# Third edge attention computed in columns with two softmax blocks; high halves of DMA-turned tiles made on GpSimd

## The edit

Layer 3 is computed in columns. A cell is a key tile j against all 1024 queries: its scores stay in the place of the exponentials, and the masked weights are the stationary operand of f32 products with the normalised nodes and a column of ones (`mix`), so nothing is turned or split. One maximum serves a whole block of cells: block 0 is cells 0 to 3, block 1 is cells 4 to 7 under the maximum of all eight. The sums of block 0 are scaled to block 1's shift (`fade`), then added and divided (`settle`). The mask is a product with the turned code after the exponential, one half of the columns on VectorE and the other on GpSimd. `minus` is no longer made in the first pass. In layer 0 GpSimd makes the high halves of all six DMA-turned tiles. The diff, cut to its core:

```diff
-MASKED_ON_PE = (0, 1, R - 1)
+FIRST_BLOCK = 4
...
-HIGH_ON_POOL = (1, 3, 5)
+HIGH_ON_POOL = CROSSED
...
-    for r in range(R - 2):
-        beside.setdefault((r + 2, "C"), []).append(("minus", r))
...
-    order += [("minus", R - 2), ("minus", R - 1)]
...
+    order += [("cells", 0, 0), on_dve, on_act, ("fill",) + t2, ("cells", 1, 0)]
+    order += [("rise", 0, 0), ("empty",) + t2, ("bend", 0, 0)] + scaled
+    return order + edge_attention()
...
+def edge_attention():
+
+    def cell(j, hf=None):
+        return [("cells", j, hf), ("rise", j, hf), ("bend", j, hf)]
+
+    def weights(j):
+        return [("spend", j), ("mask", j)]
+
+    order = [("rise", 1, 0), ("bend", 1, 0)] + cell(0, 1) + cell(1, 1) + cell(2) + cell(3) + [("peak", 0)] + cell(4)
+    order += [("cells", 5, None), ("rise", 5, None), ("peak_spread", 0), ("peak_shift", 0), ("bend", 5, None)]
+    order += [("cells", 6, None), ("rise", 6, None)] + weights(0) + [("bend", 6, None)]
+    order += [("cells", 7, None), ("rise", 7, None)] + weights(1) + [("bend", 7, None), ("peak", 1)]
+    order += [("mix", 0, 0), ("mix", 0, 1), ("peak_spread", 1)] + weights(2) + [("peak_shift", 1)] + weights(3)
+    order += [("mix", 0, 2), ("mix", 0, 3), ("witness_rows",)] + weights(4) + [("witness_count",)]
+    order += weights(5) + weights(6) + [("witness_redo",)] + weights(7) + [("fade", bank) for bank in range(3)]
+    order += [("mix", 1, k) for k in range(R - FIRST_BLOCK)] + [("settle", 0, 2), ("settle", 2, 4)]
+    for t in range(4, R):
+        order += [("mix_tile", t), ("settle", t, t + 1)]
...
-    "3": (("relu", 1), ("add", 5), ("front1", 2), ("turn", 3), ("exp", 2), "A", ("out", 4), ("front0", 0)),
...
+        hn_one = sb("hn", [P, R, D + 1], F32)
+        hn = hn_one[:, :, 0:D]
...
+        def cell_banks(j):
+
+            return (scores[:, 0:2, :], scores[:, 2:4, :], turned[:, :, :])[j % 3].rearrange("p a n -> p (a n)")
+
+        def cells(j):
+
+            return z[:, j, :] if j < Z else weighed_late[:, 2 * (j - Z):2 * (j - Z) + 2, :].rearrange("p a n -> p (a n)")
+
+        def first_mix(t):
+
+            return banks[(OUT, TURNED, TURNED + 1)[t // 3]][:, t % 3 * (D + 1):(t % 3 + 1) * (D + 1)]
+
+        def second_mix(t):
+
+            o = (t % 2) * (D + 1) if t < 4 else 0
+            return banks[(SCORES, SCORES, SCORES + 1, SCORES + 1, SCORES + 2, SCORES + 3, SPARE, OUT)[t]][:, o:o + D + 1]
+
+        def mixed(b, e):
+
+            return probs[:, :, :].rearrange("p a n -> p (a n)")[:, b * (D + 1):e * (D + 1)]
+
+        peak_cells = banks[SPARE][:, 0:P]
...
-                        elif ev[0] == "minus" and not all_types:
-
-                            r = ev[1]
-                            pool.wait_ge(adj_in[r], 16)
-                            nc.gpsimd.tensor_scalar(minus[:, r, :], code[:, r, :], -MASKED, MASKED, ALU.mult, ALU.add
-                                                    ).then_inc(minus_done, 1)
...
+                        elif ev[0] == "mask":
+
+                            j = ev[1]
+                            pool.wait_ge(spent, j + 1)
+                            nc.gpsimd.tensor_tensor(cells(j)[:, HALF:], cells(j)[:, HALF:], codeT[:, j, HALF:], ALU.mult
+                                                    ).then_inc(masked_pool, 1)
...
+                        elif ev[0] == "cells":
+
+                            _, j, only = ev
+                            if (j, only) == (0, 0):
+                                wait_emptied(pe, rows_of("wh", 2, 0, R))
+                            elif (j, only) == (1, 0):
+                                pe.wait_ge(x_added, added(2, R))
+                            elif j == 2:
+                                wait_emptied(pe, [s for s in dve_steps if s[0] == "scaled"])
+                            elif j > 2:
+                                pe.wait_ge(bent, bent_upto(j - 3))
+                            wait_emptied(pe, [s for s in dve_steps if scales_queries(s) and s[2] <= j < s[3]])
+                            qs = slice(j * P, (j + 1) * P)
+                            for hf in (0, 1) if only is None else (only,):
+                                ks = slice(hf * HALF, (hf + 1) * HALF)
+                                bank = cell_banks(j)[:, ks]
+                                wait_hi(pe, rows_of("turn_h", 3, 4 * hf, 4 * hf + 4))
+                                nc.tensor.matmul(bank, src_hi[:, 0, qs], hT_hi[:, ks], start=True, stop=False)
+                                nc.tensor.matmul(bank, src_lo[:, 0, qs], hT_hi[:, ks], start=False, stop=False)
+                                wait_emptied(pe, rows_of("turn_h", 3, 4 * hf, 4 * hf + 4))
+                                mm = nc.tensor.matmul(bank, src_hi[:, 0, qs], hT_lo[:, ks], start=False, stop=True)
+                            mm.then_inc(cells_ready, 1)
+
+                        elif ev[0] == "peak_spread":
+
+                            k = ev[1]
+                            pe.wait_ge(peak3_done, k + 1)
+                            if k:
+                                pe.wait_ge(shift3_done, k)
+                            nc.tensor.matmul(peak_cells, peak3[:, k:k + 1].to_broadcast([P, P]), ident[:, :],
+                                             start=True, stop=True).then_inc(spread3_done, 1)
+
+                        elif ev[0] == "mix":
+
+                            _, block, k = ev
+                            j = k + block * FIRST_BLOCK
+                            if (block, k) == (0, 0):
+                                pe.wait_ge(const_set, 7)
+                                pe.wait_ge(bent, bent_upto(5))
+                            elif (block, k) == (1, 0):
+                                pe.wait_ge(bent, bent_upto(6))
+                            for t in range(4 if block else R):
+                                if t == 0:
+                                    pe.wait_ge(masked_dve, j + 1)
+                                elif t == 4:
+                                    pe.wait_ge(masked_pool, j + 1)
+                                to = second_mix(t) if block else first_mix(t)
+                                group = 2 if block else 3
+                                last = (t == R - 1 or t % group == group - 1) and k == 3
+                                mm = nc.tensor.matmul(to, cells(j)[:, t * P:(t + 1) * P], hn_one[:, j, :],
+                                                      start=k == 0 and t % group == 0, stop=last)
+                                if block and last:
+                                    mm.then_inc(second_mixed, 1)
+                            if (block, k) == (0, 3):
+                                mm.then_inc(first_mixed, 1)
+
+                        elif ev[0] == "mix_tile":
+
+                            t = ev[1]
+                            if t == 4:
+                                pe.wait_ge(bent, bent_upto(7))
+                                pe.wait_ge(masked_pool, R)
+                            elif t == 6:
+                                pe.wait_ge(shift3_done, 2)
+                                pe.wait_ge(redo_ready, 1)
+                            elif t == 7:
+                                pe.wait_ge(faded, 1)
+                            for j in range(FIRST_BLOCK, R):
+                                mm = nc.tensor.matmul(second_mix(t), cells(j)[:, t * P:(t + 1) * P], hn_one[:, j, :],
+                                                      start=j == FIRST_BLOCK, stop=j == R - 1)
+                            mm.then_inc(second_mixed, 1)
...
+                        elif ev[0] == "rise":
+                            _, j, hf = ev
+                            ks = slice(0, N) if hf is None else slice(hf * HALF, (hf + 1) * HALF)
+                            act.wait_ge(cells_ready, cell_steps.index((j, hf)) + 1)
+                            nc.scalar.activation(cells(j)[:, ks], cell_banks(j)[:, ks], ACT.Relu, scale=4.0
+                                                 ).then_inc(risen, 1)
+                        elif ev[0] == "spend":
+                            j = ev[1]
+                            block = j // FIRST_BLOCK
+                            act.wait_ge(shift3_done, block + 1)
+                            if j == FIRST_BLOCK:
+                                nc.scalar.activation(fading[:, :], shift3[:, 0:1], ACT.Exp, scale=-1.0,
+                                                     bias=shift3[:, 1:2]).then_inc(fading_set, 1)
+                            nc.scalar.activation(cells(j), cells(j), ACT.Exp, bias=shift3[:, block:block + 1]
+                                                 ).then_inc(spent, 1)
+                        elif ev[0] == "fade":
+
+                            b, e = 3 * ev[1], min(3 * ev[1] + 3, R)
+                            act.wait_ge(first_mixed, 1)
+                            act.wait_ge(fading_set, 1)
```

(73 more changed lines are left out.)

164 lines of the change are left out of this document (60 added, 104 removed).

## The program it belongs to

```python
h = maximum(layernorm(x), 0)                       # ahead of each layer
# layer 0: scores of an edge type (here 0 or 1), no mask
s = leaky_relu(take(einsum('bnd,det,bme->bnmt', src, a, dst), edges), 0.2)
x = x + (softmax(s, -1) @ val) @ pw.T + pb
# layer 3
e = einsum('bid,kd,bjd->kbij', h, A, h)
e = leaky_relu(e, 0.2)
alpha = full(adj.shape, -9e15)
for t in range(4):
    alpha = where(adj == t + 1, e[t], alpha)
alpha = softmax(alpha, -1)
x = x + einsum('bij,bjd->bid', alpha, h)
```

## Baseline

| | |
|---|---|
| time, median of 3 runs | 142.58 us (142.34 to 143.84) |
| the profiled execution | 142.69 us, span 140.8 us |
| TensorE busy | 121.6 us (86%) |
| VectorE busy | 105.9 us (75%) |
| ScalarE busy | 96.2 us (68%) |
| GpSimd busy | 67.9 us (48%) |
| granted TensorE clock | 1.00 on this core |
| chain that ended last | PE 35%, DVE 18%, POOL 17%, issue 10%, ACT 9%, DMA 7% |

### Profiler output for the unedited kernel

The page is one execution under the profiler, slowest core; times in us unless marked ns, Lnnn a source line. Parts: engine busy times, 40 slices in busy tenths (PEclk is TensorE's granted clock), DMA queues, the critical chain, the costliest instruction groups (busy, mean ns, idle before and its releaser), DMA issues.

```text
span 140.8 us, 3289 instructions; the slowest of 8 cores (138.5 to 140.8 us)
## 1 busy us (share of the span) xinstructions
PE 121.6 (86%) x1177; PEld 96.5 (69%) x1179; DVE 105.9 (75%) x332; ACT 96.2 (68%) x185; POOL 67.9 (48%) x84
## 2 busy tenths in 40 slices
PE   5869989989699869989988999998677899997970
PEld 5855545437455859789976989998532588776970
DVE  0875987895988958847998399999748598878750
ACT  3067389878686617899163599997648978889610
POOL 2588413999999995542652000005740666660000
PEclk9999999999999999999999999999999999999999
DMA  3789998917699599960000000000000000002020
GB/s 103 161 198 104 126 159 146 147 31 144 124 107 192 97 199 148 193 125 2 5 0 0 0 5 0 0 5 2 2 0 0 0 0 5 0 0 79 0 63 21
DMA packets 24866, 9.48 MB, mean 67 GB/s; under 512 B 21392, under 2 KB 23568, under 8 KB 24848
## 3 DMA queue, kind: packets, MB, share of 16 engines
q1 hardware_dynamic: 23696, 7.15, 28.9%
q0 software_dynamic: 1152, 2.10, 10.5%
HBM read 5.57 MB, written 0.52 MB: 43 GB/s over the span
## 4 chain that ended last, share of the span: by engine, by line
PE 35%; DVE 18%; POOL 17%; issue 10%; ACT 9%; DMA 7%; SPq 1%; DVEq 0%; ACTq 0%; POOLq 0%
POOL src_lo L721 8%; DMA w_early<-in_early 5%; PE turned L1072 5%; POOL minus L744 3%; DVE z L1618 3%; PE out_ps L613 3%; PE out_ps L615 3%; PE out_ps L614 3%; DMA pT<-src_lo 2%; POOL src_hi L719 2%; DVE weighed_late L1618 2%; ACT probs L1304 2%; POOL val_lo L785 2%; DVE stats L1413 2%; PE scores L1056 2%
## 5 line engine op out<-in xcount | busy, mean ns | idle before, releaser
L676 POOL TENSOR_TENSOR rstd<-var_eps,minus_half 128x4 f32<-128x4 f32 (+2 forms) x12 | 9.9, 827 | 27.1 <-DVE minus_mean L1420 26.9
L613 PE MATMUL out_ps<-val_hi,pT 128*128 128x128 f16 x112 | 19.5, 219 | 2.8 <-DVE xs L1695 1.5
L1304 ACT ACTIVATE probs<-z,exp_bias 128x1024 f32<-128x1024 f32 x16 | 18.4, 1153 | 3.3 <-DVE exp_bias L1350 1.9
L615 PE MATMUL out_ps<-val_hi,pT 128*128 128x128 f16 x112 | 19.5, 219 | 0.0
L614 PE MATMUL out_ps<-val_lo,pT 128*128 128x128 f16 x112 | 19.5, 219 | 0.0
L772 POOL TENSOR_TENSOR z<-z,minus 128x1024 f32<-128x1024 f32 x5 | 10.7, 2130 | 11.6 <-ACT z L1279 11.6
L1681 DVE TENSOR_TENSOR pT<-turned,pT 128x512 f16<-128x512 f32 x20 | 12.8, 684 | 3.6 <-ACT pT L1329 3.6
L721 POOL TENSOR_TENSOR src_lo<-probs,src_hi 128x1024 f16<-128x1024 f32 x6 | 12.8, 2136 | 5.4 <-ACT src_hi L1314 5.0
L1168 ACT ACTIVATE hn<-xs,norm_bias,rstd 128x128 f32<-128x128 f32 x20 | 8.3, 483 | 8.9 <-POOL norm_bias L683 8.9
L1329 ACT ACTIVATE pT<-turned 128x512 f16<-128x512 f32 x20 | 10.8, 597 | 5.2 <-PE turned L1072 5.2
L613 PEld LDWEIGHTS out_ps<-val_hi,pT 128*128 128x128 f16 x112 | 10.9, 98 | 4.5 <-issue 3.0
(11 more groups left out here) (284 smaller groups left out, 357.3 us busy)
## 6 DMA issues: line engine op xcount, KB each, us to landing
code<-in_adj POOLq DMA_DIRECT2D x8, 256.0 KB, 9.8
xs<-in_x SPq DMA_DIRECT2D x2, 256.0 KB, 3.8
w_later<-in_later SPq DMA_DIRECT2D x1, 384.0 KB, 7.5
w_early<-in_early SPq DMA_DIRECT2D x1, 256.0 KB, 5.9
out_x<-xs SPq DMA_DIRECT2D x1, 256.0 KB, 4.2
w_early<-in_early SPq DMA_DIRECT2D x1, 195.5 KB, 7.0
codeT<-code SPq DMA_TRANSPOSE x8, 3.3
out_x<-xs SPq DMA_DIRECT2D x1, 128.0 KB, 1.8
```

The source lines that it names most:

```text
L613: nc.tensor.matmul(psum, lhs[0], rhs[0], start=start, stop=False)
L615: return nc.tensor.matmul(psum, lhs[1], rhs[0], start=False, stop=stop)
L676: ins = nc.gpsimd.tensor_tensor(rstd[:, b:e], var_eps[:, b:e], minus_half[:, b:e], ALU.pow)
L1304: nc.scalar.activation(probs[:, g % 2, :], z[:, g % Z, :], ACT.Exp, bias=exp_bias[:, g % 2:g % 2 + 1], accum_out=row_sum[:, g % 4:g % 4 + ...
```

## Measured

New time over old: 0.973, so faster.

The changed kernel took 139.13 us (median of 4 runs, 138.67 to 147.83) against 142.46 us for the kernel before (142.11 to 143.84): a ratio of 0.973, 95% interval 0.968 to 0.979, 3.3 us less. One run, 147.83 us, had one die at a lower clock and is left out of the ratio. The profiled execution took 139.25 us, with spans of 135.8 to 137.5 us (138.5 to 140.8 us before).

What follows compares the result with a forecast made beforehand. The prediction took TensorE to bound layer 3, with waits for the first weights and single cells, and GpSimd to hold up layer 0's last DMA-turned tile: -4.4 and -1.6 us sum to -6.0 us, giving 136.6 us, range 134.2 to 139.2 us.

Steps and rivals of the forecast that it cites:

- TensorE's work in layer 3: Layer 3, first score product to last addition: TensorE, the busiest engine, goes from 30.27 us of work to 25.5 us.
- The first mix: Layer 3: the first product of masked weights comes at about 115.3 us, after six scored cells, peak, shift, exponential and mask.
- About 1 us of waiting for single cells: Layer 3, from the first mix: 15.1 us of mixing plus about 1 us of TensorE waiting for cells, giving 131.4 us.
- Layer 3 as a sum: Layer 3: the end of the last addition moves from 136.8 to about 132.4 us, -4.4 us.
- The last settling: End of layer 3: the last tile's add, reciprocal and fused add cost about 1 us where one addition took 0.35 us.
- The other way that the forecast named: Layer 3: first block's four mixes don't overlap the next cell's exponential and mask, 9 us more, 145.6 us; slower by over 1% 0.02.
- Layer 0: Last DMA-turned tile waits for GpSimd, whose last low half ends some 2.3 us sooner; the gain is taken as -1.6 us.

## Afterwards

### Why the prediction was right on the direction and too high on the gain

The forecast was 136.6 us with a range of 134.2 to 139.2 us; the kernel took 139.13 us, inside by 0.07 us. It promised 6.0 us and 3.3 us came. The measured gain has three parts, read from the traces of all eight cores. In layer 3 the new order lets TensorE start the scores 1.55 us sooner, and 0.39 us of it is lost again behind them, which leaves 1.16 us. The end of the kernel behind the last addition is 1.10 us shorter. Layer 0 is 0.72 us shorter. The work taken off TensorE in layer 3, the forecast's main reason, gave nothing yet: from its first score product to the last addition TensorE is busy 27.75 us instead of 30.1 us, but the stretch went from 33.23 to 33.62 us. With GpSimd's half masks left out it lasts 30.75 us. The main cause of that, and of 3.3 us instead of 6.0 us, is that the new masks of VectorE and GpSimd shut each other out, meaning that one waits until the other's instruction is done. Without GpSimd's half masks the kernel takes 136.58 us (ratio to the kernel before 0.952 instead of 0.973), and with GpSimd working on the same data at the same moments, but into a buffer that nobody waits for, it is back at 0.9735.

- **TensorE's work in layer 3: right in kind.** 48 score products stay, turns and split products go, and 64 f32 products of 129 columns come. TensorE was busy 27.75 us between the first score product and the last addition, where it had been 30.27 us with the mask product ahead of it counted in (25.5 us forecast, without the turns of the nodes and the spreads). With GpSimd's half masks left out, the products of the masked weights (the mixes) ran without a pause in 15.17 us; the forecast had 15.1 us.
- **The first mix: the time was right by luck.** It was put at 115.3 us, 18.5 us after layer 3's first normalisation, and came 19.0 us after it. But the forecast let the scores start 6.6 us after that normalisation, as before, and gave 11.9 us to what lies between them and the first mix. They started 5.3 us after it, and what lies between took 13.7 us. The two errors nearly cancel.
- **"About 1 us of waiting for single cells": this step failed.** The forecast took the mask as a small cost on two engines that work side by side, and priced GpSimd's half at half a 2.13 us row and VectorE's not at all. A half mask of VectorE takes 0.69 us alone; beside GpSimd's, four of the eight take 1.26 to 1.65 us, and GpSimd's take 1.16 to 1.68 us. Two of five small instructions of VectorE between them (the witness, a flag computed from single columns) take 1.09 and 0.88 us instead of 0.16 us. The masks of cells 4 to 7 fell behind the exponentials, so TensorE's second block waited, and the mixing lasted 18.04 us instead of 15.17 us: 2.9 us where the forecast had 1 us.
- **Layer 3 as a sum:** from its first normalisation to the last addition it took 38.89 us instead of the forecast 35.6 us. Of these 3.3 us, 0.5 us is the later first mix, 1.9 us the mixing and 0.9 us the last settling. Without GpSimd's half masks it took 36.02 us.
- **Why that is an exclusion and not a slow instruction:** whole masks on VectorE alone, twice the elements, take 1.22 us, less than a delayed half beside GpSimd; a one-column instruction with two SBUF operands ends within 0.02 us of the GpSimd mask that it runs into (at 123.1 us on core 4); a reduction with one SBUF operand keeps its 0.16 us in the middle of a GpSimd mask; the leaky relu with one operand in PSUM keeps its 1.21 us; and in layer 3 of the kernel before, a subtraction with one operand in PSUM kept its length beside GpSimd. The Trainium skill states the rule in "SBUF — State Buffer", section "Who interferes with whom": a VectorE instruction with two SBUF inputs contends with a GpSimd instruction that reads SBUF. By that rule, the traces agree, down to the one-column instruction of 1.09 us that waits out a whole mask; no run here separates GpSimd's reads from its writes.
- **The order had a share:** moving the witness instructions to where GpSimd idles gave back 0.75 us of layer 3 (38.14 us), while five of eight masks stayed slow. The time, 138.53 us at a ratio of 0.970, isn't clear of the changed kernel's noise.
- **The last settling: undersized.** Settling is the add, reciprocal and scaled addition to x of a tile. It was put at 1 us for the last tile. Between TensorE's last product and the last addition lie 1.87 us, since the eight settlings (0.28 + 0.16 + 0.35 us for a tile by itself, 0.78 us from one to the next) queue on VectorE from 129.64 us on.
- **The other way that the forecast named did not come.** It was that the first block's four mixes don't overlap the exponential and the mask of the next cell, for 9 us more. TensorE paused once among them, for 0.5 us.
- **Layer 0: right in kind, 1.6 us forecast, 0.72 us measured.** The forecast was that the last DMA-turned tile waits for GpSimd, and that GpSimd's last low half comes 2.3 us sooner. It came 3.1 us sooner, counted from the layer's first score product, and TensorE's wait for the tile, 1.3 us, did go. But the addition that frees the output bank had ended only 0.37 us ahead of that transfer, and it ends last now: TensorE waits 0.9 us for it. So this step gave only 0.2 us. The other 0.5 us, read on one core of each kernel, is that this addition itself comes sooner: 0.3 us since an exponential that waits for an earlier low half of GpSimd starts sooner, and 0.2 us since a 128x4 instruction of VectorE takes 0.17 us where it took 0.35 us beside GpSimd. The sum took a whole wait as gain without asking what ends next. With the layer 0 part alone on the kernel before, the stretch shrank by the same 0.72 us, and the time did not move (ratio 0.999): the masks of layer 3 put elsewhere in GpSimd's order made layers 1 and 2 0.88 us longer.
- **The tail: not foreseen, -1.10 us.** From the last addition to the end it took 3.09 us and takes 1.99 us. Before, a 16 KB instruction packet starts about 0.6 us ahead of the last store's packets, and the last eight packets of the store, 4 KB of 64 KB, start within 0.02 us of that packet's end on the three cores read (139.34 and 139.34 us on core 2). In the changed kernel it ends 2 us ahead of the last store and holds nothing up. Why it moved stays open: 52 TensorE instructions less did not move it against the last addition. "Runtime: NRT & Kernel Launch" of the Trainium skill, section "Instruction fetch mechanics", states that instruction memory is refilled in 16 KiB blocks. The 16384-byte packets in the trace fit that.

So the gain is 0.72 (layer 0) + 1.16 (layer 3) + 1.10 (tail) + 0.14 us (start) = 3.1 us of the median core's span, of the 3.3 us measured. That the time landed in the range is luck: without the tail's 1.10 us, which no step of the forecast has, it would have been about 140.2 us (an estimate from these numbers), outside it. The earlier start of the scores, also not in the forecast, paid for another part. No run undid that start by itself; that the order makes it is read from the traces and the diff.

### What to carry to other kernels

When work is split between VectorE and GpSimd, look at the operands: here VectorE instructions with two SBUF operands and GpSimd's elementwise instructions took turns, also those on one column, so a whole mask on VectorE (1.22 us) was as good as two halves, and instructions with one operand in PSUM ran at their usual pace. When one engine's work shrinks, look at whether the stretch does: here TensorE was busy 2.4 us less in a stretch that got no shorter. A wait that a change removes is worth its length only up to the next wait that ends behind it, so read both. Measure stretches within each core: here most agree to a few hundredths of a microsecond where spans differ by more than one.

### What the runs showed of the hardware that was not expected

- In the kernel before, 13 matmuls that compute nothing, in TensorE's waits ahead of layer 3, hold its clock: without them the granted clock was 0.50 from 100 to 105 us on core 0, the level of 1.2 GHz, where it is 1.00 with them, and the kernel took 144.41 instead of 142.53 us.
- With VectorE making whole masks, the granted clock fell to 0.66 to 0.68 from 115 to 120 us on cores 2, 5 and 6 after a wait of TensorE, and stayed at 1.00 on core 1 in the same program, whose wait was alike; about 1.1 us per core hung on it.
- An instruction packet of 16 KB took 0.9 to 2.8 us, and a store's last 4 KB waited for it: in the kernel before, every core's span ends 1.44 to 1.52 us after that packet does.
- Two operands in SBUF are not the only case of waiting for GpSimd. With GpSimd's masks moved to 74 us, a VectorE normalisation of 128x128 with one tensor operand and a scalar per partition (`hn<-hn,rstd`) took 1.07 us instead of 0.28 us and ended 0.08 us behind GpSimd's instruction. What tells it from the leaky relu and the reduction, which didn't wait, no run here shows.
